# Three filler matmuls in the steps with short side work, in a recurrence with a fused feed-forward layer

### What is the reference?

```python
z = sigmoid(einsum('bld,ed->ble', x, Wg) + bg)
def step(h, inp):
    x_t, z_t = inp
    error = x_t - (h @ Wr.T + br)
    h_new = decay_factor * h + one_minus * (z_t * error)
    return (h_new, h_new)
_, ys = scan(step, h0, (x_t_first, z_t_first))   # 2048 steps in sequence
y = layernorm(ys) * ln_w + ln_b
attn = einsum('bld,ed->ble', y, Wo) + bo
...
h = layernorm(x) * (1 + ca) + sa;  x = x + ga * attn(h)
h = layernorm(x) * (1 + cb) + sb
x = x + gb * proj(gelu(fc(h)))     # 8-bit rounded weights and a low-rank term of rank 16
```

### What was edited?

Steps whose unit is an output projection (16 positions of a block) or one of the two pairs of transposes now get three fillers ahead of the unit. Steps without a unit keep their six, and all others keep none. The fillers stand in the program between the step's matmuls and the unit, with the same wait.

```diff
+    def short_at(w, po):
+
+        return ((w + 1 < NCH and po in (TG_AT, TG_AT + 1))
+                or (w >= LAG and (WO_AT <= po < WO_AT + 16 or po in (T2_AT, T2_AT + 1))))
+
-    def spare_tensor(te, t):
+    def spare_tensor(te, t, count):
         o = 512 * ((t + 1) % 2) + 256
         if t:
             te.wait_ge(s_cs, t)
-        for i in range(6):
+        for i in range(count):
             te.matmul(ps_sc[:, o:o + 192], wgT[:, i * 128:(i + 1) * 128], wrT[:, i * 256:i * 256 + 192],
                       start=True, stop=True, skip_group_check=True)
...
                 if t < NCH * 128 - 1 and not unit_at(w, po):
-                    spare_tensor(te, t)
+                    spare_tensor(te, t, 6)
+                elif t < NCH * 128 - 1 and short_at(w, po):
+                    spare_tensor(te, t, 3)
```

### What does the profiler show before the change?

How to read it: one execution, slowest core, us unless ns; L and a number is a source line. 1 busy time by engine, 2 the same in 40 slices (tenths; PEclk the granted TensorE clock), 3 DMA queues, 4 the chain that set the end, 5 groups by cost and what they waited for, 6 DMA issues and landing times.

```text
span 4684.9 us, 205389 instructions; the slowest of 8 cores (4664.9 to 4684.9 us)
## 1 busy us (share of the span) xinstructions
PE 4163.5 (89%) x79334; PEld 2548.7 (54%) x79334; DVE 3109.8 (66%) x16681; ACT 1371.8 (29%) x2322; POOL 823.7 (18%) x1264
## 2 busy tenths in 40 slices
PE   6757777799999999899999999999999999989896
PEld 1235455565555556565656565656565656555554
DVE  1348877677777777777677777677777777767760
ACT  1042036441414142423323241414141414121213
POOL 1211013220303030202121112111121212010202
PEclk9979999999999999999999999999999999999998
DMA  7423347623231414141414132323232232323135
GB/s 202 127 59 124 114 126 211 146 68 99 68 108 59 117 51 121 42 123 41 124 50 117 56 109 65 101 73 98 76 90 81 88 88 70 93 66 102 57 111 162
DMA packets 255023, 454.85 MB, mean 97 GB/s; under 512 B 58736, under 2 KB 92144, under 8 KB 250928
## 3 DMA queue, kind: packets, MB, share of 16 engines
q1 hardware_dynamic: 248960, 416.15, 30.6%
q0 software_dynamic: 5104, 25.55, 2.1%
HBM read 407.56 MB, written 33.55 MB: 94 GB/s over the span
## 4 chain that ended last, share of the span: by engine, by line
PE 66%; DVE 14%; issue 6%; DVEq 3%; DMA 2%; ACT 2%; ACTq 1%; POOL 1%; POOLq 0%; SPq 0%
PE ps_sc L1029 41%; PE ps_f L1131 10%; PE ps_p L1156 10%; DVE s_tp L774 7%; DVE uv_st L777 4%; DVEq L775 2%; PE ps_f L1055 2%; DVE h L727 2%; PE ps_f L1136 1%; DMA h<-W_fc 1%; DMA h<-W_proj 1%; PE ps_sc L1185 0%; ACT h L886 0%; DVEq L767 0%; POOL h L676 0%
## 5 line engine op out<-in xcount | busy, mean ns | idle before, releaser
L1029 PE MATMUL ps_sc<-wrT,uv_st 128*2 128x256 bf16 x65504 | 2185.9, 273 | 245.8 <-DVE uv_st L777 205.3
L1029 PEld LDWEIGHTS ps_sc<-wrT,uv_st 128*2 128x2 bf16 x65504 | 1417.6, 84 | 1054.2 <-issue 857.3
L774 DVE STREAM_TRANSPOSE s_tp<-ps_sc 128x160 f32<-128x160 f32 x4094 | 1262.9, 308 | 518.1 <-PE ps_sc L1029 514.4
L777 DVE TENSOR_TENSOR_SCAN uv_st<-s_tp,s_cst 128x10 bf16<-128x10 f32 x8188 | 1062.4, 171 | 320.0 <-issue 25.8
L1131 PE MATMUL ps_f<-actT,wring 128*128 128x256 bf16 x4096 | 586.6, 275 | 0.3 <-DMA wring<-wqfc_h 0.3
L1156 PE MATMUL ps_p<-wring,h 128*128 128x512 bf16 x2048 | 525.0, 381 | 2.0 <-DMA wring<-wqpr_h 1.9
L967 ACT ACTIVATE h<-ps_f,bfc_fm,vecs 128x256 bf16<-128x256 f32 x512 | 288.5, 563 | 810.1 <-PE ps_f L1136 809.4
L766 DVE TENSOR_TENSOR ps_sc<-uv_st,ps_sc 128x32 f32<-128x32 bf16 x2047 | 399.3, 195 | 184.4 <-issue 12.4
L770 DVE TENSOR_TENSOR s_cst<-ps_sc,uv_st 128x32 f32<-128x32 f32 x2047 | 393.2, 192 | 162.9 <-issue 11.3
L1131 PEld LDWEIGHTS ps_f<-actT,wring 128*128 128x128 bf16 x4096 | 365.9, 98 | 146.0 <-issue 107.0
L1185 PE MATMUL ps_sc<-wrT,wgT 128*128 128x192 bf16 x3066 | 338.9, 246 | 94.3 <-DVE s_cst L770 89.4
(11 more groups left out here) (185 smaller groups left out, 2444.7 us busy)
## 6 DMA issues: line engine op xcount, KB each, us to landing
wring<-wqfc_h SPq DMA_DIRECT2D x512, 256.0 KB, 2.8
wring<-wqpr_h SPq DMA_DIRECT2D x512, 256.0 KB, 2.8
h<-W_fc SPq DMA_DIRECT2D x64, 512.0 KB, 3.9
h<-W_proj SPq DMA_DIRECT2D x64, 512.0 KB, 4.1
wmodf<-wmod POOLq DMA_DIRECT2D x24, 1024.0 KB, 7.4
xg<-x SPq DMA_DIRECT2D x128, 128.0 KB, 2.4
x<-x SPq DMA_DIRECT2D x128, 128.0 KB, 2.4
out<-x SPq DMA_DIRECT2D x32, 512.0 KB, 2.9
```

What stands on the lines that cost most here:

```text
L774: ve.transpose(s_tp[:, 16 + 32 * k0:16 + 32 * k1], ps_sc[:, o + 32 * k0:o + 32 * k1])
L777: ve.tensor_tensor_scan(uv_st[:, cur + 16 * g + 2 * k0:cur + 16 * g + 2 * k1], s_tp[:, g + 32 * k0:g + 32 * k1 - 15:16], s_cst[:, 16 * g + ...
L1029: mm = te.matmul(ps_sc[32 * j:32 * j + 2, o:o + 256], uv_st[:, yk:yk + 17:16], wrT[:, k * D + 256 * j:k * D + 256 * (j + 1)], start=(k == ...
```

### What were the times without the change?

| | us |
|---|---|
| time, median of 3 runs | 4688.29 (4683.95 to 4691.44) |
| the profiled execution's own time | 4686.44 |
| its span, slowest core | 4684.9 |
| spans of the 8 cores | 4664.9 to 4684.9 |
| PE busy | 4163.5 (89%) |
| DVE busy | 3109.8 (66%) |
| mean granted clock of TensorE, core by core | 0.982 to 0.985 |
| fillers, L1185 PE, 3066 matmuls in the trace | 338.9 busy |

### Faster or slower?

Change in run time: +0.29%.

| | before | after |
|---|---|---|
| time, median of 9 runs, us | 4688.29 | 4704.95 |
| ratio of the undisturbed runs, 95% interval | | 1.0029 (1.0017 to 1.0042) |
| the profiled execution's own time / its span, us | 4686.44 / 4684.9 | 4704.95 / 4703.4 |
| PE busy, us | 4163.5 | 4180.5 |
| fillers (L1185 before, L1190 after) | 3066 | 3966 |

The kernel is slower by 0.29%, which is 13.6 us of 4688.29 (8 to 20 by the interval). In some runs the cores of one die had a lower clock; the ratio leaves those out, the medians don't. The experiments ran with a second set of runs of the kernel before, to which their ratios refer.

What follows compares the result with a forecast made beforehand. The prediction took VectorE's recurrence to set the step time, with TensorE's work barely fitting. Costs of 3 us (delayed s_cst), 1 or 2 us (instructions) and 2 us (late projection steps) made about +6 us: 4694 us, range 4683 to 4716.

Steps and rivals of the forecast that it cites:

- nothing to gain: In the main loop, fillers could only raise the clock, and the granted clock was already 1.00 in every stretch read.
- VectorE's chain sets the step: In output-projection steps, VectorE's state, transposes and scans set the 1.99 us; TensorE's side work has to fit in between.
- three fillers and the projection end at 1.86 us, or 1.93: In projection steps, TensorE would be free at about 1.86 or 1.93 us, before the next step at 1.99: barely fits.
- about 0.06 more: In projection steps, time needed beyond the 0.49 us over which the projection's three matmuls start: about 0.06 us.
- The strided weight load: First weight load of the projection, 0.15 us; if not hidden behind a short filler, TensorE is free at 1.93 us.
- the steps with transposes fit easily: In steps whose unit is transposes, these would end at about 1.8 us, well before the next step at 1.99.
- the step with VectorE's extra product: Once a block the diagonal product delays s_cst by about 0.3 us, pushing that step some 0.2, 15 times: 3 us.
- Usual projection steps late by 0.01 or 0.02: Some of the 240 projection steps may be late by 0.01 or 0.02 us: 2 us more in all.
- the way to 4712: Slower case: the margin is missing and each of 240 projection steps grows by 0.1 us, giving 4712 us.
- 1 or 2 us for a longer instruction list: Over the whole kernel, about 900 fillers add instructions, costing 1 or 2 us.
- the way to 4678: Faster case: TensorE's idling causes late steps and fillers remove 30 of 0.35 us, giving 4678; faster was given 0.07.
- The likeliest class: For the whole kernel's time, a change within 0.2% was given 0.54, slower 0.39, faster 0.07.

### Why was the prediction right in sign and half the size?

The main cause, first. The kernel became 13.6 us slower, and by its trace the 240 output-projection steps account for all of it (15.3 us). Each output-projection step ends with a matmul whose 129 moving columns are read 64 bytes apart (one bf16 in every 32). It lasts 0.378 us in the trace against 0.220 us when the same 129 columns lie side by side, and TensorE can start the next step only 0.306 us after its start, not 0.147. With three fillers ahead of the projection, which wait for VectorE's `s_cst` and so start 1.06 us into the step, TensorE is ready for the next step at 2.04 us after the step's start, while VectorE's chain has the next state ready for a start at 1.995. With 129 columns read side by side from another tile and all fillers kept, the projection steps cost 5.9 us over the kernel before instead of 15.3, and the kernel took 1.0001 times the time before (0.9988 to 1.0014, where the changed kernel has 1.0017 to 1.0042).

- That there is nothing to gain, since the granted clock is 1.00 (the 2.4 GHz level) in the main loop before: this held. It is 1.00 after as well, over the whole span it is 0.982 to 0.985 before and after, and the step's length where TensorE has room is 1.995 or 1.996 us with fillers or without. The Trainium skill, page "TensorE: Matmul & The Clock Gate", section "Part 1: The HAM clock gate (the "warmup" mystery)", describes a clock at 2.4 GHz while the engine is busy; the traces agree, and the clock was already there in the steps that got the fillers.
- That VectorE's chain sets the step and TensorE's work has slack in it: right for the kernel before. In the changed kernel the distance from the last unit matmul to the next step's first weight load is 0.306 us in practically every projection step. The end of these steps has gone over to TensorE, clearly in those that take 2.03 us or more; in the steps of 2.00 us between them both engines end within 0.02 us of each other.
- That three fillers and the projection end at 1.86 us, or 1.93: this is the step that failed, as the next step can begin only at 2.04. The failing term is "about 0.06 more" for the last matmul, from whose start to the next step 0.306 us go by. It was worked out as if 129 columns cost what they cost elsewhere. Of the missing 0.25 us the slow read is 0.16; the other 0.09 are what TensorE takes beyond the columns, from the last matmul to the next step's first weight load, even when they lie side by side (0.147 at the least, where matmuls of 128 columns follow each other after 0.055). The rest of the sum was 0.06 too long: from the first of the projection's three matmuls to the last it takes 0.43 us behind fillers, not 0.49. With the fillers moved behind the projection, the matmul behind the slow one starts 0.20 us later. The trace of the kernel before had hinted at it: that one matmul is shown with 0.38 us, where one filler of 192 columns has 0.24. The strided weight load, of which I was afraid, didn't matter: the projection starts 0.25 us after the first of the three fillers, which is three times their spacing.
- That the steps with transposes fit easily: right. Their medians stayed at 1.995 and 1.996, and with the new fillers in these steps alone the kernel took 0.9994 times the time before (0.9968 to 1.0019).
- That the step with VectorE's extra product grows by 0.2 us, 3 us in all: right in mechanism, too small. It grows by 0.38 (2.380 against 1.996), 5.3 us in all. With the third matmul's columns read side by side it's 3.6, near what was forecast, so most of this miss is the same term. With the fillers placed behind the projection it's 0.6.
- Not foreseen: the first projection step of a block, 3.4 us. Three waits of its unit used to be passed while the step's matmuls ran; queued behind the fillers' wait they are passed one after another, some 0.11 us apart, with the engine idle. With the columns read side by side this position costs 1.1 us.
- Usual projection steps late by 0.01 or 0.02, 2 us in all: it was 0.03 in the mean (6.6 us over 210 steps), unevenly: eight positions of a block at 2.03 to 2.04, six at 2.00. I had priced 0.1 us each as the way to 4712, with a missing margin; the truth lies between.
- 1 or 2 us for a longer instruction list: no run shows such a cost. With the transposes' fillers alone it can't be seen.
- That fillers could remove late steps, the way to 4678: they didn't. Of the 210 usual projection steps 7 took more than 2.25 us on a core before, and 15 after.

The sum came to 6 us, measured are 13.6: the direction held, the size was half. The likeliest class, a change within 0.2%, was missed: it was 0.29%, in the class that had been given 0.39.

The Trainium skill, page "SBUF — State Buffer", section "Door 1: The DMA port swizzle", says that SBUF is read in lines of 16 bytes, that each access which goes to a new line pays a penalty, and that bf16 may be strided by up to 8 elements for free. A stride of 32 elements is beyond that, and this case agrees: 0.158 us more for 129 columns, 1.2 ns for each, with the reservation that the run without the stride read another tile. What lies between strides of 1 and 32 wasn't tried.

That the first position's cost comes from the order of its waits was read from the times at which they are passed, and from its fall to 1.2 us with the fillers behind the unit; it wasn't isolated in a run of its own.

### What carries over to other kernels?

Before work goes into a gap, measure how long the engine is really taken by the neighbours of the gap, in a place where it's the limit; compare the shown durations of matmuls with their columns, and look at how the operands of one that is too long are read: here 129 columns took 0.38 us and 192 took 0.24. A wait that is added ahead of a unit also delays everything the queue could have passed early. With the fillers behind the projection its steps cost 7.7 us instead of 15.3, so behind the unit that matters is the better place for them, though not a free one. And look at the granted clock first: it was already at 1.00 here, and the fillers brought nothing.

### What did the runs show of the hardware?

- Moving operand with a 64-byte stride: 0.378 us against 0.220 for 129 bf16 columns side by side in another tile, 0.158 more. The strided weight load is recorded with 0.143 us against 0.096 for a filler's, yet the projection starts no later for it behind fillers that are 0.08 us apart. Without fillers its two matmuls start 0.27 us apart, behind fillers 0.215.
- Three waits of TensorE that were already met were passed early, at 0.60 to 0.87 us of a step whose matmuls end at 1.05. Behind an unmet wait they were passed at 1.11 to 1.33, about 0.11 us apart.
- In steps that VectorE limits, the next step's first weight load starts 0.116 us after the end of the last scan of the first part (median in every kernel here; 0.114 to 0.117 from the 1st percentile to the 95th in the projection steps of the kernel before). Where TensorE limits, this distance grows (0.161 us in the median of the projection steps after the change): a second sign of which engine ends the wait.
